# Criss-cross attention: a ring of eight column pairs in place of four, and three units of the next image loaded behind the columns

## The edit

The ring gets eight places, and so each later pair is asked for eight pairs ahead. In SyncE's order, pairs 4 to 7 stand among the units 2 and 3 of the next image, and the units 4, 5 and 6 stand behind pair 15. To make room in SBUF, two small tiles of the scale computation are replaced by tiles of the softmax that are idle then, and the scratch for dynamic DMA is made smaller.

```diff
-    RING = 4
-
-    BEHIND_V = [("col", 0), ("x", 0), ("col", 1), ("x", 1), ("col", 2), ("x", 2), ("col", 3), ("x", 3), ("x", 4)] + \
-        [("col", n) for n in range(RING, HALF // 2)] + [("x", 5), ("x", 6)]
+    RING = 8
+
+    BEHIND_V = [("col", 0), ("x", 0), ("col", 1), ("x", 1), ("col", 2), ("col", 3), ("x", 2), ("col", 4), ("col", 5),
+                ("x", 3), ("col", 6), ("col", 7)] + [("col", n) for n in range(RING, HALF // 2)] + \
+        [("x", 4), ("x", 5), ("x", 6)]
...
-        amax_line = sb("amax_line", [32, 32], F32)
-        amax_all = sb("amax_all", [P, 32], F32)
...
-                dve.tensor_scalar(amax_line[:], amax_top[:].to_broadcast([32, 32]), 1.0, None,
+                dve.tensor_scalar(mj_row[0:32, :], amax_top[:].to_broadcast([32, 32]), 1.0, None,
                                   ALU.mult).then_inc(amax_step, 1)
...
-                    last = dve.transpose(amax_all[32 * q:32 * q + 32, :], amax_line[:])
+                    last = dve.transpose(mj_col[32 * q:32 * q + 32, :], mj_row[0:32, :])
...
-                dve.tensor_scalar(bound[:], amax_all[:, 0:1], l1_all[:, 0:1], 2.0 ** -90, ALU.mult,
+                dve.tensor_scalar(bound[:], mj_col[:, 0:1], l1_all[:, 0:1], 2.0 ** -90, ALU.mult,
                                   ALU.max).then_inc(scale_step, 1)
...
-    nc = bacc.Bacc("TRN2", target_bir_lowering=False, num_devices=1)
+    nc = bacc.Bacc("TRN2", target_bir_lowering=False, num_devices=1, dynamic_dma_scratch_size=1024)
```

## What the kernel has to compute

```python
B, C, H, W = 16, 512, 64, 64              # CQ = C // 8 = 64, all float32
q = einsum('bchw,oc->bohw', x, Wq) + bq   # k and v alike, v with 512 channels
e_h = einsum('bchw,bcgw->bhwg', q, k)     # along the column, own place -1e30
e_w = einsum('bchw,bchu->bhwu', q, k)     # along the row
att = softmax(concatenate([e_h, e_w], axis=3), axis=3)
out_h = einsum('bcgw,bhwg->bchw', v, att[..., :h])
out_w = einsum('bchu,bhwu->bchw', v, att[..., h:])
out = gamma[0] * (out_h + out_w) + x
```

## The kernel as it stood

| | |
|---|---|
| time, median of 3 | 3266.6 us (3259.36 to 3270.78) |
| profiled execution | 3284.13 us, span 3282.3 us |
| TensorE (PE) busy | 2943.2 us (90%) |
| VectorE (DVE) busy | 2327.4 us (71%) |
| ScalarE (ACT) busy | 1952.1 us (59%) |
| GpSimd (POOL) busy | 1353.0 us (41%) |
| mean granted TensorE clock | 0.973 of full |
| v_ring<-v_dram | 256 loads of 512 KB, median 5.6 us to landing |
| xs<-x_dram | 256 loads of 512 KB, median 8.9 us to landing |
| DVE L791, a column tile pair added to xs | 256, mean 1284 ns, 328.0 us |
| DMA, over the span | 176 GB/s |

### Its profile

The page is one execution under the profiler, slowest core; times in us unless marked ns, Lnnn a source line. Parts: engine busy times, 40 slices in busy tenths (PEclk is TensorE's granted clock), DMA queues, the critical chain, the costliest instruction groups (busy, mean ns, idle before and its releaser), DMA issues.

```text
span 3282.3 us, 68562 instructions
## 1 busy us (share of the span) xinstructions
PE 2943.2 (90%) x24064; PEld 2591.0 (79%) x24064; DVE 2327.4 (71%) x2681; ACT 1952.1 (59%) x3347; POOL 1353.0 (41%) x871
## 2 busy tenths in 40 slices
PE   5989989899898998989889898997989989899896
PEld 5888878888788887878778787887878878788786
DVE  6678676786767857678586785867758677586765
ACT  5647557465565655756566564665646656466573
POOL 4434344343444334443344533445334453344532
PEclk9999999999999999999999999999999999999998
DMA  5383664936549365493744837448374583745736
GB/s 158 87 286 113 186 206 94 306 89 195 195 99 325 71 215 176 104 314 75 236 153 123 295 72 243 148 123 293 76 261 129 137 274 77 262 127 152 258 86 224
DMA packets 526676, 577.77 MB, mean 176 GB/s; under 512 B 49632, under 2 KB 443360, under 8 KB 526304
## 3 DMA queue, kind: packets, MB, share of 16 engines
q1 hardware_dynamic: 505824, 539.41, 53.1%
q10 hardware_dynamic: 20480, 33.57, 4.0%
HBM read 270.80 MB, written 268.44 MB: 164 GB/s over the span
## 4 chain that ended last, share of the span: by engine, by line
PE 64%; DVE 9%; issue 9%; DMA 8%; ACT 5%; ACTq 2%; POOL 2%; SPq 1%; DVEq 0%; POOLq 0%
PE ps L420 16%; PE ps L421 15%; PE ps L422 15%; DMA v_ring<-v_dram 7%; PE ps L524 4%; PE ps L474 3%; PE ps L526 3%; PE ps L525 3%; PE ps L475 3%; DVE xs L782 2%; ACTq L553 2%; DVE split_lo L318 2%; DVE k_low L688 1%; DVE q_parts L683 1%; POOL pt L865 1%
## 5 line engine op out<-in xcount | busy, mean ns | idle before, releaser
L318 POOL TENSOR_TENSOR split_lo<-xs,split_hi 128x1024 fp32r<-128x1024 f32 x288 | 698.0, 2424 | 1257.3 <-ACT split_hi L546 1250.1
L420 PE MATMUL ps<-wv_hi,split_hi 128*128 128x512 f32 x2048 | 819.0, 400 | 1.9 <-DVE v_rows L732 1.9
L421 PE MATMUL ps<-wv_lo,split_hi 128*128 128x512 f32 x2048 | 814.9, 398 | 0.0
L422 PE MATMUL ps<-wv_hi,split_lo 128*128 128x512 f32 x2048 | 806.9, 394 | 0.0
L732 DVE SCALAR_TENSOR_TENSOR v_rows<-ps,v_mul,v_rows 128x512 f16<-128x512 f32 x512 | 368.7, 746 | 467.3 <-ACT v_rows L606 463.4
L546 ACT ACTIVATE split_hi<-xs 128x1024 fp32r<-128x1024 f32 x368 | 385.7, 1052 | 344.2 <-PE ps L422 255.2
L606 ACT ACTIVATE v_rows<-ps,v_mul 128x512 f16<-128x512 f32 x512 | 344.2, 682 | 402.4 <-PE ps L422 354.0
L524 PE MATMUL ps<-pt,v_ring 128*128 128x128 f16 x2048 | 377.6, 228 | 116.7 <-DMA v_ring<-v_dram 103.9
L791 DVE SCALAR_TENSOR_TENSOR xs<-ps,out_mul,xs 128x1024 f32<-128x1024 f32 x256 | 328.0, 1284 | 205.8 <-PE ps L526 199.3
L420 PEld LDWEIGHTS ps<-wv_hi,split_hi 128*128 128x128 f32 x2048 | 387.4, 189 | 97.1 <-DVE v_rows L732 3.7
L422 PEld LDWEIGHTS ps<-wv_hi,split_lo 128*128 128x128 f32 x2048 | 384.6, 188 | 98.1
(11 more groups left out here) (94 smaller groups left out, 6138.5 us busy)
## 6 DMA issues: line engine op xcount, KB each, us to landing
xs<-x_dram SPq DMA_DIRECT2D x256, 512.0 KB, 8.9
v_dram<-v_rows SPq DMA_DIRECT2D x2048, 64.0 KB, 2.1
v_ring<-v_dram SPq DMA_DIRECT2D x256, 512.0 KB, 5.6
out_dram<-xs SPq DMA_DIRECT2D x256, 512.0 KB, 7.4
k_high<-k_high ACTq DMA_DIRECT2D x128, 128.0 KB, 2.5
k_low<-k_low ACTq DMA_DIRECT2D x128, 128.0 KB, 2.6
wv_t_sb<-wv_t_dram SPq DMA_DIRECT2D x1, 1024.0 KB, 6.3
wv_sb<-wv_dram SPq DMA_DIRECT2D x1, 1024.0 KB, 9.3
```

The source lines that it names most:

```text
L318: eng.tensor_tensor(by_row(slot("lo", s)), x_tiles(m, rows_of(s)), by_row(slot("hi", s)).bitcast(F32), ALU.subtract).then_inc(lo_split_poo ...
L420: pe.matmul(dst, lh, rh, start=(c == 0), stop=False)
L421: pe.matmul(dst, lh, rl, start=False, stop=False)
L422: last = pe.matmul(dst, ll, rh, start=False, stop=(c == CH - 1))
```

## Measured

Change in run time: -3.2%.

| | before | after |
|---|---|---|
| time, median | 3268.69 us (3259.36 to 3278.46) | 3164.84 us (3163.32 to 3170.45) |
| ratio | | 0.9683, 95% interval 0.9660 to 0.9706 |
| profiled execution | 3284.13 us | 3170.45 us |
| column stages, sum of 16 | 515.2 us | 416.2 us |
| of it at half clock (1.2 GHz) | 81.9 us | 17.1 us |

A column stage is counted in the trace from the start of the first matmul that reads `v_ring` to the end of the last one of that image; a q and k stage from its first product to the first score matmul; a gap lies between the two. The times at half clock are the stretches that the trace records at that level, cut to these stages. The profiled executions are 113.7 us apart, 99.0 us of them in the column stages.

What follows compares the result with a forecast made beforehand. TensorE was taken as held by ring loads in the column stage; 5 us of waits plus 2 us of clock, less about 1 us, gave 6 to 6.5 us an image, about 100 us over 16 images: 3167 us, between 3120 and 3220.

Steps and rivals of the forecast that it cites:

- the depth of the ring: Column stage: with four pairs, pair 4 is asked for only after pair 0 is used, landing up to 10.7 us later.
- The term of the waits: Column stage: 5 of the 6.5 us an image that TensorE waits for ring loads would go.
- The term of the clock: Column stage: 2 us an image of clock loss would go with the waits; clock 0.83 of full after the stall.
- The term given back: Head of the next image: units 4 to 6 and the stores crowd there, costing about 1 us an image.
- The rate: Column stage loads: 394 GB/s needed, 367 GB/s when well fed; pairs 6 to 15 just in time or 1-2 us late.
- The other side: Next image's q and k writes wait for delayed stores, TensorE idles at half clock: 3300 us; slower given 0.05.

## Afterwards

### Why the prediction was right

**The outcome.** I forecast 3167 us; the kernel took 3164.84 us, 3.17% less than before. The cause is what the forecast was built on: in the column stage of every image TensorE stood idle for `v_ring`, the ring of transposed v pairs reloaded from DRAM. These waits fell from 103.9 to 21.7 us, and the column stages from 515.2 to 416.2 us in all, which is 99.0 of the 113.7 us between the two profiled executions. Two thirds of the waits before, 69.0 us, were for one load in each image, that of pair 4; it stood behind loads for the next image and could be asked for only when pair 0 was used up. The two small tiles folded into others and the smaller DMA scratch changed nothing (ratio 0.9996 with them alone).

**Which part of the change did it.** I said that the cause was the depth of the ring, and named the units of the next image, in front of pair 4 in the queue, only in passing. That weighting was wrong. With four places kept and unit 4 alone moved behind the last pair, the kernel reached 0.9822 of the time before; with eight places and the old list of loads, 0.9849. Each is about half of the gain in time, and their product, 0.9674, is the whole, 0.9683, within what the runs can tell; in the column stages alone the order saved 64.4 us and the depth 39.0 us.

The wait that I explained by the depth, the one for pair 4, is the one that the depth alone didn't move: 69.0 us over all images before, 66.7 us with eight places and the old list, 23.6 us with four places and unit 4 out of the way, 1.2 us with both. With eight places and the old list, pair 4 still stands behind units that nobody needs until the next image; with four places it can't be asked for before pair 0 is used up, whatever the order. What the depth did was to take away the waits for the later pairs, 34.9 us before and 1.2 us with it. The forecast didn't suffer from this error only because the change held both edits and the waits were taken off as one sum; that is luck.

**The term of the waits: 5 us an image.** It measured 82.2 / 16 = 5.1 us. What was taken as left over, 1.5 us, measured 1.4 us.

**The term of the clock: 2 us an image.** In the column stages 81.9 us were at half clock before and 17.1 us after. Of the 99.0 us of the stages, 82.2 are waits for the ring, and waits for GpSimd gave 16.7 back; what is left is 99.0 - 82.2 + 16.7 = 33.5 us, 2.1 us an image. This looks like the forecast, but not all of it is the clock. TensorE was busy in only 62.9 of the 81.9 us before and in 16.5 of the 17.1 us after; the rest fell into its waits, where a slow clock costs nothing. Half of the 46.4 us between them is 23.2 us, and the matmuls that ran slowly, counted from start to start, lost 29.5 us before and 7.4 after: the clock was worth 1.4 to 1.5 us an image. The other 10 us are, as an estimate, mostly the beginnings of waits. The trace counts a wait from the end of the last matmul, 0.22 us after its start, although the next could have started 0.06 us after it, and the column stages had 73 waits before and 33 after: 40 times 0.16 us is 6.4 us. The Trainium skill, page "TensorE: Matmul & The Clock Gate", section "Terms", puts the penalty of a throttled stretch at its time multiplied by the share of clock pulses held back; for the 64.8 us between the two kernels that would be an estimate of 32.4 us, and the trace agrees with it only for the part in which TensorE was busy.

The experiments show that the length of a wait matters, not only the sum. Two kernels each waited 64 to 68 us for the ring: the one with 70 waits of 0.9 us had 13.7 us at half clock, the one with 17 waits of 4.0 us had 75.1 us, and its column stages were 25 us longer (14.6 us more of waits for GpSimd have a part in that). The other kernels fall in line: with the long wait for pair 4 in place, 75 to 89 us of the column stages were at half clock, and with no wait for the ring over 2.7 us at most 24 us. Before the change the wait that did it was the one for pair 4, right behind the second set of transposes:

```profile
1206.36 0.61 PE L485 MATMUL ps<-ident,s_col 128*128 128x128 f32 x4
1211.31 0.22 PE L524 MATMUL ps<-pt,v_ring 128*128 128x128 f16 x1 [4.34 <-DMA v_ring<-v_dram]
```

**The term given back: 1 us an image, wrong in its place.** I put it at the head of the next image, where units 4 to 6 and the stores would crowd. The q and k stages took 619.7 us after and 623.3 us before; nothing was given back there. The 16.7 us that were given back, 1.0 us an image, came in the column stage itself, where TensorE now met the low parts of the probabilities that GpSimd makes (22.2 us of waits, 5.5 before). The size was right by luck.

**The rate.** I had taken 367 GB/s as what the DMA engines give, below the 394 GB/s that TensorE needs in this stage, and so pairs just in time or late by a microsecond or two. The engines moved 370 to 407 GB/s in the stage after, and the kernel before already had a stretch at 410 GB/s (1250 to 1260 us), so 367 was no ceiling. Yet bytes in front of a pair still cost: with unit 4 put back in front of pair 8, the waits were 49.7 us and the ratio 0.9760 in place of 0.9683; with unit 3 taken out of the way as well, the waits were down to 3.3 us, and the ratio to the kernel before came to 0.9555. In each case the wait was for the first pair behind the unit: pair 8 behind unit 4 (32.6 us), pair 6 behind unit 3 (20.4 us after the change, none with the unit gone). So what was left of the ring's wait was the queue in front of the pairs.

**The other side.** The strongest case against was that late units push the stores back and the next image's q and k writes wait for them. The mechanism exists, but not in the change itself. With units 1 to 6 all behind the last pair, ScalarE waited 42.1 us for stores, up to 5.7 us at a time, the q stages with their gaps grew from 654.4 to 701.5 us, and what the column stages had won (38 us more than after the change) was lost again: ratio 0.9688. With unit 4 late and four places ScalarE waited 16.0 us for stores; after the change it has no such wait.

**What stays open.** The list of the change also puts pairs 4 to 7 among units 2 and 3, which needs eight places. From eight places with the old list to the change the waits for the ring fell from 67.9 to 21.7 us; unit 4 accounts for 28 us of it, and what is left was not measured by itself. Why the waits for GpSimd fell from 22.2 to 11.2 us when unit 3 was moved too wasn't tried either. The gaps at the seven turns of the loop differ from kernel to kernel (24 to 44 us in all, 43.4 before and 34.7 after) without a pattern that these runs explain, so the 9 us of them in the difference of the two profiles aren't put down to the change.

### What to carry to other kernels

Where an engine waits for a ring of loads, count two things apart: how far ahead of its use a load can be asked for, and how many bytes that are wanted later stand in front of it in the same queue; here each was worth about half. Ask load by load which of the two holds it: more places in the ring did nothing for the one load that the order held back, and that was the longest wait. Moving late-needed loads behind urgent ones pays until something else in the queue, here the stores that the next image's writes wait for, comes late in its turn, so look at who waits behind them. And look at the longest wait, not only at the sum: with idle spells of 4 us TensorE spent 75.1 us of these stages at half clock, while as much waiting in pieces of 0.9 us left it 13.7 us.

### What the runs showed of the hardware

The core's DMA engines moved 407 GB/s in a stretch of 9 us with loads of v pairs and x queued without a break, where the second and third stretch of the stage before gave 270 and 303 GB/s with each load asked for only when a place came free. The Trainium skill, page "DMA: Bandwidth & Descriptors", section "Bandwidth", says that around 358 GB/s is what a core gets from HBM when both cores of the domain stream, and 435 GB/s the limit of the fabric; with one core running, the 407 GB/s lie between them.

The length of single waits goes with the clock more than their sum does. In the column stages, 63.7 us of waits for the ring with none over 2.7 us came with 13.7 us at half clock, and 67.9 us with fifteen over 3 us came with 75.1 us. Of the 81.9 us at half clock before the change, 19.0 us fell into waits of TensorE and cost nothing.

The two halves of the change added up (0.9822 and 0.9849, together 0.9683), as they act on different waits: the order on the one for pair 4, 69.0 us down to 23.6, the depth on those for the pairs behind it, 34.9 us down to 1.2.
